# Transposing the softmax weights by DMA instead of by TensorE in a fused expert and attention layer

### What is the reference?

```python
x = x + 0.5 * ffn(layernorm(x), gate_w, expert_w)
x = x + attn(layernorm(x), Wqkv, Wout, bout)
x = x + 0.5 * ffn(layernorm(x), gate_w, expert_w)      # x is [2, 8192, 1024] f32

def ffn(x, gate_w, expert_w):                         # one of 8 experts for each token
    chosen = argmax(einsum('bsh,eh->bse', x, gate_w), -1)
    return x + expert_w[chosen] @ x
def attn(x, Wqkv, Wout, bout):                        # 16 heads of 64
    q, k, v = split(x @ Wqkv); q, k = rope(q), rope(k)
    p = softmax(q @ k.T / 8 + window_bias)            # keys at most 128 away
    return (p @ v) @ Wout + bout
```

### What does the change do?

The transposes of P (pp to pT) leave TensorE, and the copy leaves ScalarE: SyncE issues one transposing DMA from SBUF to SBUF for each pair, 192 KB, in slot order. There are three buffers pp and four buffers pT; the product with the values comes two slots after its pair's slot number instead of one. The PSUM bank of p_t becomes a second p_o. The output projection is one slot later in the table, and one of the layer-norm transposes as well. The loaded rows (lx) have three buffers instead of four, to make room in SBUF. The weight copy to bf16 is cut to 32 pieces and its rows into runs of 256 elements, 1 KB of f32; the bf16 loads are 32 pieces of 512 KB, of which 20 are issued one a slot from slot 123 (the last ones past the last pair) and 12 after the end of the stage. Row loads and stores and these weight loads share SyncE's queue with the transposes, as they shared it with each other before.

The hunks that only move buffers in SBUF, rename semaphores or replace a 4 by a 3 for the row ring are left out.

```diff
@@ -55,7 +55,7 @@
 def wout_slot(n):
-    return MAIN0 + 8 * (n + 1) + 2
+    return MAIN0 + 8 * (n + 1) + 3
...
@@ -110,7 +110,7 @@
-LN_AT = [-4, -3, -2, -1, 2, 4, 6, 8] + [MAIN0 + s for s in (8, 13, 18, 23, 30, 37, 45, 53, 66, 76)]
+LN_AT = [-4, -3, -2, 0, 2, 4, 6, 8] + [MAIN0 + s for s in (8, 13, 18, 23, 30, 37, 45, 53, 66, 76)]
 LN_SLOT = {u: t for t, u in enumerate(LN_AT)}
 OT_SLOT = {wout_slot(n) - 1: n for n in range(16)}
...
@@ -341,8 +341,7 @@
         ptx = [ps.enter_context(nc.psum_tensor(f"ptx{i}", [128, 1024], BF16)) for i in range(2)]
     with ExitStack() as ps:
         p_s = ps.enter_context(nc.psum_tensor("p_s", [128, 1024], F32))
-        p_t = ps.enter_context(nc.psum_tensor("p_t", [128, 1024], BF16))
-        p_o = ps.enter_context(nc.psum_tensor("p_o", [128, 512], F32))
+        p_o = [ps.enter_context(nc.psum_tensor(f"p_o{i}", [128, 512], F32)) for i in range(2)]
         p_d = ps.enter_context(nc.psum_tensor("p_d", [128, 1024], F32))
         p_a = ps.enter_context(nc.psum_tensor("p_a", [128, 512], F32))
         p_b = ps.enter_context(nc.psum_tensor("p_b", [128, 1024], BF16))
...
@@ -351,6 +350,15 @@
     qq3 = qq[:].rearrange("p (d t) -> p d t", t=1024)
     vv4 = vv[:].rearrange("p (t h c) -> p t h c", h=16, c=65)
     nb_all = 5
+    EARLY = 10
+    def turned(j):
+        return s_pt[j % 4], 16 * (j // 4 + 1)
+    def load_w1(eng, i):
+        h, k, c = i // (2 * KC), i // 2 % KC, i % 2 * 2048
+        eng.dma_start(w_k[h][k][:, c:c + 2048], wbf_d[h, k, :, c:c + 2048]).then_inc(s_w1, 16)
     def dense_ready(key):
...
@@ -492,30 +500,21 @@
                     done += m
             mm.then_inc(s_sc, 1)
-        def turn_p(j):
-            t.wait_ge(s_ex, 2 * j + 2)
-            if j:
-                t.wait_ge(s_ptev, j)
-            for i in range(6):
-                mm = t.transpose(p_t[:, i * 128:(i + 1) * 128],
-                                 pp[j % 2][:, i * 128:(i + 1) * 128], idb[:])
-            mm.then_inc(s_tr, 1)
         def weigh(j):
             n, hp = j // 8, j % 8
             qt = n + 1
-            t.wait_ge(s_ptev, j + 1)
+            t.wait_ge(*turned(j))
             og = 3 * n + hp // 3
-            if hp % 3 == 0 and og:
-                t.wait_ge(s_on, og)
+            if hp % 3 == 0 and og >= 2:
+                t.wait_ge(s_on, og - 1)
             if hp == 0:
                 for h in range(2):
                     sm_, cnt = dense_ready(("v", qt + 1, h))
                     t.wait_ge(sm_, cnt)
             for h in range(2):
                 for i in range(3):
-                    mm = t.matmul(p_o[:, ((hp % 3) * 2 + h) * 65:((hp % 3) * 2 + h + 1) * 65],
-                                  pT[j % 2][:, (h * 3 + i) * 128:(h * 3 + i + 1) * 128],
+                    mm = t.matmul(p_o[og % 2][:, ((hp % 3) * 2 + h) * 65:((hp % 3) * 2 + h + 1) * 65],
+                                  pT[j % 4][:, (h * 3 + i) * 128:(h * 3 + i + 1) * 128],
                                   vv4[:, (qt - 1 + i) % 10, 2 * hp + h, :],
                                   start=i == 0, stop=i == 2)
             mm.then_inc(s_pv, 1)
...
@@ -613,10 +612,8 @@
                 dense(key)
             for key in ROPE.get(u, []):
                 swap(key)
-            if 0 <= j < NP:
-                turn_p(j)
-            if 0 <= j - 1 < NP:
-                weigh(j - 1)
+            if 0 <= j - 2 < NP:
+                weigh(j - 2)
         t.wait_ge(s_axev, len(AX_ORD))
         t.drain().then_inc(s_bar, 1)
         t.wait_ge(s_bar, 2 * nb_all)
...
@@ -818,7 +815,7 @@
             v.wait_ge(s_pv, j + 1)
             if hp == 2 and n:
                 v.wait_ge(s_tb, TB_ORD[("ot", n - 1)] + 1)
-            o3 = p_o[:, 0:m * 65].rearrange("p (h c) -> p h c", c=65)
+            o3 = p_o[(3 * n + hp // 3) % 2][:, 0:m * 65].rearrange("p (h c) -> p h c", c=65)
             v.wait_ge(s_on, 3 * n + hp // 3)
             mine(v.reciprocal(rcp[:, 0:m], o3[:, :, 64]))
             settled()
...
@@ -964,20 +961,14 @@
         def exps(j):
-            if j >= 2:
-                s.wait_ge(s_tr, j - 1)
+            if j >= 3:
+                s.wait_ge(*turned(j - 3))
             for h in range(2):
                 i = 2 * (j % 2) + h
                 s.wait_ge(s_mx, 2 * j + h + 1)
-                s.activation(pp[j % 2][:, h * 384:(h + 1) * 384],
+                s.activation(pp[j % 3][:, h * 384:(h + 1) * 384],
                              p_s[:, h * 512: h * 512 + 384], AF.Exp,
                              bias=mxn[:, i:i + 1], scale=-1.0).then_inc(s_ex, 1)
-        def lift_p(j):
-            s.wait_ge(s_tr, j + 1)
-            if j >= 2:
-                s.wait_ge(s_pv, j - 1)
-            s.copy(pT[j % 2][:], p_t[:, 0:768]).then_inc(s_ptev, 1)
         def lift_raw(key):
             kind, a, b = key
...
@@ -1040,8 +1031,6 @@
                 rstd(mv[:, 2 * x + 1:2 * x + 2], rst[:, x:x + 1], s_mv, x + 1, s_r1)
             if u in norm1_at:
                 norm1(norm1_at[u])
-            if 0 <= j < NP:
-                lift_p(j)
         s.drain().then_inc(s_bar, 1)
         s.wait_ge(s_bar, 2 * nb_all)
...
@@ -1176,9 +1165,12 @@
                 rope_table(table_at[u])
             if u in bias_at:
                 add_bias(bias_at[u])
-            if MAIN0 <= u < MAIN0 + 64 and u % 4 == 0:
-                i = (u - MAIN0) // 4
-                g.dma_start(wbf_d[i // KC, i % KC], wexp_d[i // KC, i % KC]).then_inc(s_wcv, 16)
+            if MAIN0 <= u < MAIN0 + 64 and u % 2 == 0:
+                i = (u - MAIN0) // 2
+                h, k, c = i // (2 * KC), i // 2 % KC, i % 2 * 256
+                g.dma_start(wbf_d[h, k].rearrange("p (e f) -> p e f", f=512)[:, :, c:c + 256],
+                            wexp_d[h, k].rearrange("p (e f) -> p e f", f=512)[:, :, c:c + 256]
+                            ).then_inc(s_wcv, 16)
         g.drain().then_inc(s_bar, 1)
         g.wait_ge(s_bar, 2 * nb_all)
...
@@ -1206,9 +1198,9 @@
         def load_n(x):
-            if x >= 4:
-                p.wait_ge(s_nm, x - 3)
-            p.dma_start(lx[x % 4][:], x1_d[x * 128:(x + 1) * 128, :]).then_inc(s_lx[x % 4], 16)
+            if x >= 3:
+                p.wait_ge(s_nm, x - 2)
+            p.dma_start(lx[x % 3][:], x1_d[x * 128:(x + 1) * 128, :]).then_inc(s_lx[x % 3], 16)
         def load_x1(n):
             if n >= 2:
...
@@ -1222,35 +1214,41 @@
                 p.wait_ge(*dense_ready(("wo", n, h)))
             p.dma_start(x2_d[n * 128:(n + 1) * 128, :], x2[n % 2][:]).then_inc(s_x2st[n % 2], 16)
-        def load_w1(i):
-            h, k = i // KC, i % KC
-            p.dma_start(w_k[h][k][:], wbf_d[h, k]).then_inc(s_w1, 16)
-        load_at = {LN_AT[x] - 6: x for x in range(18)}
+        load_at = {max(LN_AT[x] - 6, LN_AT[x - 3] - 1 if x >= 3 else -14): x for x in range(18)}
         loadx1_at = {wout_slot(n) - 4: n for n in range(16)}
         store2_at = {wout_slot(n) + 2: n for n in range(16)}
-        early = 11
+        def turn_p(j):
+            p.wait_ge(s_ex, 2 * j + 2)
+            if j >= 4:
+                p.wait_ge(s_pv, j - 3)
+            p.dma_start(pT[j % 4][:].rearrange("p (i q) -> p i q", q=128), pp[j % 3][:],
+                        transpose=True).then_inc(s_pt[j % 4], 16)
         for u in range(-14, END):
+            j = u - MAIN0
+            if 0 <= j + 1 < NP:
+                turn_p(j + 1)
             if u in load_at:
                 load_n(load_at[u])
             if u in loadx1_at:
                 load_x1(loadx1_at[u])
             if u in store2_at:
                 store_x2(store2_at[u])
-            if u == MAIN0 + 110:
-                p.wait_ge(s_wcv, 16 * 2 * KC)
+            if u == MAIN0 + 111:
+                p.wait_ge(s_wcv, 16 * 4 * KC)
                 p.wait_ge(s_ro, len(R_ORD))
                 p.wait_ge(s_dn, max(D_ORD[k] for k in D_ORD if k[0] != "wo") + 1)
                 p.wait_ge(s_nm, 18)
-                for i in range(early):
-                    load_w1(i)
+            if 0 <= u - (MAIN0 + 111) < 2 * EARLY:
+                load_w1(p, u - (MAIN0 + 111))
         p.drain().then_inc(s_bar, 1)
         p.wait_ge(s_bar, 2 * nb_all)
-        for i in range(early, 2 * KC):
-            load_w1(i)
+        for i in range(2 * EARLY, 4 * KC):
+            load_w1(p, i)
     pad = keep("pad", 8, F32, 4)
     gw_raw = keep("gw_raw", KC * NE, F32, 4)
```

More of the change, by code:

```diff
@@ L184, in build_program @@
     s_rp = ring("ld_rope", 2)
-    s_lx = ring("ld_x1n", 4)
+    s_lx = ring("ld_x1n", 3)
     s_x1b = ring("ld_x1", 2)
@@ L230, in build_program @@
     s_ex = sem("exps")
-    s_tr = sem("p_transposed")
-    s_ptev = sem("p_evicted")
+    s_pt = ring("p_transposed", 4)
     s_pv = sem("pv")
@@ L277, in build_program @@
     xnT = [at(f"xnT{i}", 49152 + i * 8192, [128, KC * 512], BF16) for i in range(2)]
[L278 to L282, removed]
+    lx = [at(f"lx{i}", 65536 + i * 4096, [128, D], F32) for i in range(3)]
```

(21 more changed lines are left out.)

### What does the profiler show before the change?

How to read it: one execution, slowest core, us unless ns; L and a number is a source line. 1 busy time by engine, 2 the same in 40 slices (tenths; PEclk the granted TensorE clock), 3 DMA queues, 4 the chain that set the end, 5 groups by cost and what they waited for, 6 DMA issues and landing times.

```text
span 966.3 us, 18280 instructions; the slowest of 8 cores (956.2 to 966.3 us)
## 1 busy us (share of the span) xinstructions
PE 709.7 (73%) x4968; PEld 400.8 (41%) x5048; DVE 527.0 (55%) x1377; ACT 477.0 (49%) x782; POOL 324.0 (34%) x317
## 2 busy tenths in 40 slices
PE   5830057999235787889898888889888788419996
PEld 2110023554022344455555555555566555215553
DVE  0032126777142475667667666665667544357783
ACT  0000035465053255667677756676575656126662
POOL 1043023876400343222323312222122101356874
PEclk9965568999668999999999998999999866659999
DMA  8999993653699722649677692211011493274641
GB/s 268 247 180 170 192 195 114 222 189 128 142 221 208 122 45 44 132 92 139 132 132 110 132 156 52 67 44 45 7 45 46 145 329 137 97 275 139 205 164 61
DMA packets 33677, 134.60 MB, mean 139 GB/s; under 512 B 7216, under 2 KB 8880, under 8 KB 28336
## 3 DMA queue, kind: packets, MB, share of 16 engines
q0 software_dynamic: 22784, 79.62, 41.5%
q1 hardware_dynamic: 10800, 53.82, 16.8%
HBM read 157.95 MB, written 50.33 MB: 216 GB/s over the span
## 4 chain that ended last, share of the span: by engine, by line
PE 52%; DMA 16%; DVE 13%; issue 10%; ACT 4%; POOL 2%; another core or an unknown queue 1%; DVEq 1%; SPq 0%; ACTq 0%; POOLq 0%
PE big L397 13%; PE p_d L558 11%; DMA xs<-x,idx 7%; PE p_d L543 6%; PE p_d L534 4%; DMA xtg<-xt 4%; DVE raw L859 3%; PE p_a L598 3%; DMA lx<-x 3%; PE p_t L500 2%; PE big L461 2%; DMA x<-x 2%; PE p_s L488 2%; ACT pp L972 2%; DVE p_s L809 2%
## 5 line engine op out<-in xcount | busy, mean ns | idle before, releaser
L1158 POOL TENSOR_TENSOR t<-raw,rc 128x512 bf16<-128x512 bf16 (+2 forms) x80 | 81.2, 1017 | 376.9 <-ACT raw L992 361.5
L972 ACT ACTIVATE pp<-p_s,mxn 128x384 bf16<-128x384 f32 x256 | 139.4, 584 | 92.4 <-DVE mxn L809 90.8
L397 PE MATMUL big<-w,xTs 128*128 x745 | 180.3, 393 | 3.6 <-ACT xTs L945 1.1
L809 DVE CUSTOM_DVE_ANT_0 p_s<-p_s,msk 128x384 f32<-128x384 f32 x256 | 137.5, 578 | 39.0 <-PE p_s L488 38.2
L980 ACT COPY pT<-p_t 128x768 bf16<-128x768 bf16 x128 | 102.6, 802 | 54.7 <-PE p_t L500 51.6
L397 PEld LDWEIGHTS big<-w,xTs 128*128 128x128 bf16 x768 | 75.5, 100 | 88.2 <-issue 12.8
L859 DVE TENSOR_TENSOR raw<-p_a,rsn 128x512 bf16<-128x512 f32 (+2 forms) x80 | 48.6, 608 | 81.0 <-PE p_a L569 80.4
L769 DVE SCALAR_TENSOR_TENSOR xs<-big,xs 128x512 f32<-128x512 f32 x96 | 64.8, 689 | 34.3 <-PE big L397 32.8
L920 ACT ACTIVATE lnv<-smv,epsc 128x1 f32<-128x1 f32 x48 | 14.2, 295 | 138.4 <-DVE smv L734 138.3
L413 PE MATMUL ptx<-idb,xn 128*128 128x128 bf16 x384 | 32.1, 232 | 68.2 <-ACT xn L936 68.2
L1078 POOL TENSOR_SCALAR xs<-xs,sat,sbt 128x1024 f32<-128x1024 f32 x48 | 57.4, 1196 | 54.2 <-ACT xn L936 52.3
(11 more groups left out here) (117 smaller groups left out, 1098.8 us busy)
## 6 DMA issues: line engine op xcount, KB each, us to landing
w<-wexp POOLq DMA_DIRECT2D x16, 1024.0 KB, 43.5
wexp_bf<-wexp POOLq DMA_DIRECT2D x16, 1024.0 KB, 12.2
w<-wexp_bf SPq DMA_DIRECT2D x16, 1024.0 KB, 15.4
xtg<-xt SPq DMA_DIRECT2D x5, 2048.0 KB, 18.2
lx<-x SPq DMA_DIRECT2D x18, 512.0 KB, 9.8
x<-x SPq DMA_DIRECT2D x16, 512.0 KB, 5.9
x2d<-x SPq DMA_DIRECT2D x16, 512.0 KB, 3.2
wv<-wqkv POOLq DMA_DIRECT2D x1, 2048.0 KB, 24.9
```

The source lines that it names most:

```text
L397: mm = t.matmul(dst, lhsT, w_k[p][k][:, bass.ds(v, 512)], start=k == 0, stop=k == KC - 1)
L809: v.tensor_tensor_reduce(sc, sc, edge, 1.0, -NEG, ALU.add, ALU.min, mxn[:, i:i + 1]).then_inc(s_mx, 1)
L972: s.activation(pp[j % 2][:, h * 384:(h + 1) * 384], p_s[:, h * 512: h * 512 + 384], AF.Exp, bias=mxn[:, i:i + 1], scale=-1.0).then_inc(s_e ...
L1158: g.tensor_tensor(t1[i % 3][:, 0:m * 128], raw[i % 4][:, 0:m * 128], rc[c % 2][:, f0:f0 + m * 128], ALU.mult).then_inc(s_t1, 1)
```

### What were the times without the change?

| | |
|---|---|
| time, median of 3 runs (lowest to highest) | 972.12 us (971.93 to 977.53) |
| the profiled execution's own time | 967.85 us |
| its span on the slowest core, core 6 | 966.3 us |
| spans of all cores | 956.2 to 966.3 us |
| TensorE matmul busy | 709.7 us (73%) |
| VectorE busy | 527.0 us (55%) |
| ScalarE busy | 477.0 us (49%) |
| GpSimd busy | 324.0 us (34%) |
| chain that ended last | TensorE 52%, DMA 16%, VectorE 13%, issue 10%, ScalarE 4% |
| DMA of the span | 134.60 MB, mean 139 GB/s |

### Faster or slower?

New time over old: 1.0539, so slower.

The changed kernel takes 1031.66 us, median of 4 runs, against 974.38 us: the ratio is 1.0539, with a 95% interval of 1.0449 to 1.0629. It is slower by about 52 us. (Ratios leave out disturbed runs, medians don't, so a ratio and its medians can differ a little.) The forecast was 936 us.

The account below looks back on a forecast made before the run. TensorE's work was taken as nearly the whole bound of the attention stage. The sum was 972 - 42 (TensorE) + 4 (late transposes) + 2 (longer pipeline) = 936 us, between 905 and 1000 us 8 times in 10.

Parts of the forecast that it names:

- the longer pipeline: In the attention stage: the values come two slots after the exponentials, costing one slot, plus 2 us beyond what it overlaps.
- TensorE as nearly the whole bound: Attention stage: TensorE busy 3.24 us a pair, 2.69 after, still over the 2.47 us round; 60% of 69.7 us, minus 42.
- a transpose should usually fit: Attention's DMA transposes: some 6 us available, a plain 512 KB store lands in 3.2; sometimes late, plus 4 us.
- something that delays transposes: Row loads ahead of a transpose in the same queue will sometimes make it late, plus 4 us.
- The end of the jam at 783 to 806 us against a lower clock: Late attention: small weight loads end the jam (DMA share 0.85), against TensorE's less busy time and clock of 0.57; zero.
- The strongest way to the other side: Attention: a transpose keeps its queue over 3.8 us; at 4.2 us a pair, 1023 us; slower by over 1%: 0.28.

### Why was the prediction wrong?

**The main cause.** The changed kernel is 52 us slower because the change moved the pairs' own steps onto the DMA engines, which are busy with the weight copies for the first half of attention (a DMA share of 0.62 there before, 0.94 after), and tied the row loads to the pace of the pairs. With the weight copies left out the changed kernel took 987.5 instead of 1031.7 us (ratio 1.013 instead of 1.054, 40 of the 52 us), while the kernel before took its usual time without them (974.1 us, ratio 1.0003). With both copies and transposing DMAs left out the changed kernel took 971.7 us (ratio 0.997), so the rest of the change costs nothing in all.

**How far off.** The forecast's terms add up to 36 us less, and the kernel took 52 us more. Of these 88 us, 42 are work taken from TensorE that was to show and, when it was left out alone, didn't. The other 46 lie with the DMAs, for which, with the longer pipeline, the forecast had 6 us.

**The step that failed: TensorE as nearly the whole bound, so that 60% of its 69.7 us of transposes come back, minus 42 us.** I compared TensorE's mean work of a pair (3.24 us, then 2.69) with the shortest round of a pair through the score bank (2.47 us), as if the larger of the two set the pace; the pairs took 3.79 us. With the transposes and the copy to pT left out of the kernel before and nothing in their place, it took 973.0 us, ratio 0.9997 (0.9975 to 1.0018): the term is zero there. TensorE's busy time in the stage fell by 34.2 us, and its wait for exponentials before new scores grew from 18.8 to 48.3 us. The engine was busy 85% of the time, but it was not what the pairs waited for once it had less to do. Scores, maximum and exponentials of one pair go through one bank in turn, with other work of three engines in fixed order between them; that this round is the limit is read from the waits, not tested with a second bank. The 69.7 us were also too much to take off TensorE's busy time: about 25 us of them lay under other groups of matmuls, and the matmuls that were left took about 11 us longer, at a clock of 0.90 instead of 0.93. The changed order did gain something outside the stretch with copies: its first 8 and last 56 pairs took almost 10 us less in all (42.6 and 191.1 against 45.6 and 197.7 us), where my count would have had 21. How much of that is TensorE's work, the second p_o bank, the values one slot later or the weight loads in small steps wasn't separated.

**The second step that failed: a transpose should usually fit, plus 4 us for late ones.** The worry had the right sign and a sixth of the size: leaving the transposing DMAs out of the changed kernel took 24 us off, give or take 9 (ratio 1.029 instead of 1.054). Away from the copies a transpose landed in 2.8 us at the median, near the 3.2 us of a 512 KB store from which I judged it; beside them the median was 6.8 and the longest 12.8 us. Three buffers for P then hold up the exponentials, which waited 20.8 us, and the products with the values 12.3 us, in 292 us.

**The row loads, which I had only as something that delays transposes.** It is the other way round as well: the queue now waits for the exponentials of each pair, so a row load can't be issued ahead, and VectorE waits for it in front of the next maximum, 21.1 us in all where it was 1.1 before, though the loads landed no later (a median of 6.2 us against 6.8). Issuing these loads earlier took 14 us off the changed kernel, and 18 us off the one without transposing DMAs. Pacing alone, put into the kernel before, cost nothing in the total (ratio 1.0016): the stage was 8 us longer and began 8 us earlier. 1 KB copies alone cost nothing (0.9984). What lies between is, by my reading, a combination: loads issued late, and row loads that took up to 11.8 us to land beside the copies (3.9 us at the median and 6.5 at most in the changed kernel without copies). Which of the finer copies, the third instead of the fourth row buffer and the shifted tables it needs wasn't separated.

**The end of the jam at 783 to 806 us against a lower clock, set at zero.** This was not tested by itself. The x1 row load that stood behind 11 MB of weight loads landed after 21.7 us before, and those near the end of the stage after 7.0 at most in the changed kernel; but beside it seven pairs ran in 23 us before, 3.3 us each where the mean was 3.79, so it hadn't held up the pairs. The last 57 pairs of the slowest core took 5.6 us less in all.

**The strongest way to the other side**, that a DMA transpose keeps its queue for over 3.8 us, because of small pieces or the weight copies, gave 1023 us, near the 1032 measured. It was right about the side and about the copies, and not about the mechanism, so the near hit is luck. A transpose keeps the queue for 1.2 us at the median; what holds up the pairs is its time to land, and beside it the row loads that are issued late. The transposes alone move (DMA share and GB/s in 40 slices of 0.25 us, 680 to 690 us of the changed kernel; the issue line has no size):

```profile
DMA  0000299940000000999700000000000000000799
GB/s 0 0 0 0 49 223 212 213 90 0 0 0 0 0 0 13 197 221 207 147 2 0 0 0 0 0 0 0 0 0 0 0 33 0 0 0 0 159 214 215
...
pT<-pp SPq DMA_TRANSPOSE x3, 2.7
```

In the slices with a share of 0.9 or more that is 197 to 223 GB/s, in packets of 256 bytes (768 of them a transpose in the packet records of core 6).

**Open.** The transposing DMAs still cost 16 us with the copies left out, though TensorE waited for one of them for only 1.4 us there. By the profiles this cost lies in the 64 pairs that also have the row loads (256.8 against 248.3 us), and none in the last 56 (192.0 against 191.3). Row loads queue behind a transpose's 1.2 us of issue in the chain of that kernel (two loads of 3.7 and 6.5 us), but this wasn't tested; no kernel had the row loads in another queue. Of the 28 us without transposing DMAs, 10 remained with the row loads early; loads of x1 rows, 13.2 and 15.3 us, stood in that kernel's chain.

### What carries over to other kernels?

Before work is taken from the busiest engine, leave it out altogether and time that. One run says what a free replacement would bring in the same order of work, and here that was nothing (ratio 0.9997). A step that goes to DMA meets the DMAs that are already there (a transpose landed in 6.8 us beside the weight copies and in 2.8 us away from them), so look at the DMA share of that stretch, and price the latency beside that traffic, not alone. And a queue that begins to wait for the compute can't run ahead any more: row loads that had been early became waits here, 21.1 us of VectorE's time where it was 1.1.

### What did the runs show of the hardware?

A DMA transpose of 128x768 bf16 from SBUF to SBUF moved as 768 packets of 256 bytes. It took 1.2 us of SyncE's queue at the median and, where no weight copies ran, 2.8 us to land (664 to 800 us of the changed kernel); with no other DMA issued (680 to 690 us) it moved 197 to 223 GB/s while it moved. Beside DRAM-to-DRAM copies with a cast (372 to 664 us) it took 6.8 us to land at the median. With P's transposes left out of the kernel before, and 8% of TensorE's busy time in the attention stage with them (380.1 instead of 414.3 us), its mean granted clock there was 0.90 instead of 0.93, and the values' projection took 417 instead of 401 ns a matmul over the whole kernel, on the same core. The busy times of groups of matmuls overlapped (484.0 us of groups in a window with 414.3 us of busy time): a group of 69.7 us left the kernel, and the busy time of the window fell by 34.2 us.
